# Four attention layers in one kernel: context pieces first in the queue, layer weights behind units 4 and 5

### Which function is being tuned?

```python
def _L0_xattn_ref(...):                      # layers 1 and 3 alike
    q, k, v = hidden @ Wq, ctx @ Wk, ctx @ Wv          # inner = 16 * 64
    logits = einsum('bhqd,bhkd->bhqk', q, k) * 64 ** -0.5
    col_bias[:, token_indices_A] = -20 * (1 - mask_A)   # set, B after A
    col_bias[:, token_indices_B] = -20 * (1 - mask_B)
    out = softmax(logits + col_bias) @ v
    return out @ Wo + bo + hidden
def _L2_xattn_ref(...):
    q = rmsnorm(x) * norm_w @ wq                         # k, v: 4 heads of 16
    return x + (softmax(q k / 4) @ v) @ wo
x = _L0(x); x = _L1(x); x = _L2(x); x = _L3(x)
```

### What was edited?

The masks and the token indices, until now two transfers of ScalarE's queue, become the first 116 columns of the first context piece, and that piece leads the queue. Unit 0's keys and the first value piece stand ahead of the first queries (`FIRST = 3`). VectorE and ScalarE split the context at the start, and the second warm-up is left out. The value weights of unit 0 come ahead of x with the first query weights, unit 1's weights ahead of the rest of the query weights. The weights of layers 1 and 2 move behind units 4 and 5, the residual rows behind unit 4. The fill pieces, the places of the queries and the engine that scales the first layer's even heads are set anew.

```diff
-WARM_UP, WARM_UP_AGAIN = 5, 1
+MASKS_TOKENS = S + 4
+WARM_UP = 5
 FILL = (
-    {"queries": "2120", "scores": "20000000", "transpose": "12111211", "attend": "10011010", "output": "01010011", "turn": "1"},
-    {"queries": "0110", "scores": "00000020", "transpose": "21000000", "attend": "21102010", "output": "01001000", "keys2": "0", "turn": "1"},
-    {"queries2": "10", "scores": "01112000", "transpose": "00001010", "attend": "00001000", "output": "0001", "turn": "1"},
-    {"queries": "0010", "scores": "00000000", "transpose": "10100000", "attend": "00100100", "output": "00010000"},
+    {"queries": "4010", "scores": "00000000", "transpose": "11111111", "attend": "11002101", "output": "01000001", "turn": "2"},
+    {"queries": "1010", "scores": "01130001", "transpose": "00200000", "attend": "01010010", "output": "01101000", "keys2": "0", "turn": "1"},
+    {"queries2": "10", "scores": "01111000", "transpose": "00011010", "attend": "00001000", "output": "0001", "turn": "1"},
+    {"queries": "0010", "scores": "00000001", "transpose": "10000000", "attend": "10100100", "output": "00000000"},
 )
+FIRST = 3
-QUERY_SLOTS = ((-1, -1, 0), (-1, 0, 1), (0,), (-1, 0, 2))
+QUERY_SLOTS = ((-1, 0, 0), (-1, 0, 2), (0,), (-1, 0, 3))
-NORM = (("act","dve"),("dve","pool"),("dve","pool"),("dve","dve"))
+NORM = (("dve","pool"),("dve","pool"),("dve","pool"),("dve","dve"))
...
+    steps.extend(fill[:FIRST])
+    del fill[:FIRST]
...
+            sp.dma_start(first_flat[:, 0:MASKS_TOKENS + TP + QW], io["first"]).then_inc(sems["dma_ctx0"], 16)
+            for c in range(1, CTC):
+                sp.dma_start(first[:, c], io["ctxT_wk"][c - 1]).then_inc(sems[f"dma_ctx{c}"], 16)
+            sp.dma_start(wv_raw[0][:], io["wv"][0]).then_inc(sems["dma_wv0"], 16)
             sp.dma_start(x_wq[:, 0, :, 0:S + first_quarter], io["xT_wq"]).then_inc(sems["dma_x_wq"], 16)
-            for c in range(CTC):
-                sp.dma_start(first[:, c], io["ctxT_wk"][c]).then_inc(sems[f"dma_ctx{c}"], 16)
-            sp.dma_start(wv_raw[0][:], io["wv"][0]).then_inc(sems["dma_wv0"], 16)
+            unit_weights(1)
             sp.dma_start(wq[:, 0, :, first_quarter:], io["wq"][0][:, :, first_quarter:]).then_inc(sems["dma_wq0"], 16)
-            unit_weights(1)
             sp.dma_start(wo[:, 0], io["wo"][0]).then_inc(sems["dma_wo0"], 16)
-            sp.dma_start(rows_in[:], io["rows"]).then_inc(sems["dma_rows"], 16)
             unit_weights(2)
             unit_weights(3)
             sp.dma_start(wk2_raw[:], io["wk2"]).then_inc(sems["dma_wk2"], 16)
+            unit_weights(4)
+            sp.dma_start(rows_in[:], io["rows"]).then_inc(sems["dma_rows"], 16)
+            unit_weights(5)
+            layer_weights(1)
             sp.dma_start(wq2[:], io["wq2"]).then_inc(sems["dma_wq2"], 16)
             sp.dma_start(wo2[:], io["wo2"]).then_inc(sems["dma_wo2"], 16)
-            layer_weights(1)
-            for u in range(4, 2 * QUARTERS):
-                unit_weights(u)
+            unit_weights(6)
+            unit_weights(7)
             layer_weights(2)
...
                     if step == ("queries", 0, 0):
-                        warm_up(WARM_UP_AGAIN)
                         token_bias()
...
-            act.dma_start(tok_i[:], io["tokens"]).then_inc(sems["dma_masks"], 16)
-            act.dma_start(masks[:], io["masks"]).then_inc(sems["dma_masks"], 16)
+            split_context()
...
                     if step == ("queries", 0, 0):
                         token_bias(0)
-                        split_context()
+                    elif step == ("keys", 0, 1):
                         split_values_weights(0)
-                        token_bias(1)
-                        token_bias(2)
...
                     elif step == ("values", 0, 2):
                         split_values_weights(1)
+                        token_bias(1)
+                        token_bias(2)
...
             token_bias()
+            split_context()
...
-                    if step == ("queries", 0, 0):
-                        split_context()
+                    if step == ("keys", 0, 1):
                         split_first_weights()
...
-                if step == ("values", 3, 0):
+                if step == ("attend", PAIRS - 3):
                     pool.wait_ge(sems["dma_rows"], 16)
                     base(0, x_in)
+                if step == ("values", 3, 0):
```

More of the change, by code:

```diff
@@ L198, in split @@
             return [sb(name + "_hi", shape, F32R), sb(name + "_lo", shape, F32R)]
-        first = sb("first", [P, CTC, TP + QW])
+        first_flat = sb("first", [P, MASKS_TOKENS + CTC * (TP + QW)])
+        first = first_flat[:, MASKS_TOKENS:].rearrange("p (c w) -> p c w", c=CTC)
         ctx_raw, wk_first = first[:, :, 0:TP], first[:, :, TP:]
@@ L225, in program @@
         x_in, norm_w = rows_in[:, 0:C], rows_in[:, 4 * C:5 * C]
-        masks = sb("masks", [BIAS_ROWS, S])
+        masks = first_flat[0:BIAS_ROWS, 0:S]
         bo = [rows_in[:, (1 + i) * C:(2 + i) * C] for i in range(3)]
@@ L235, in program @@
         no_bias = sb("no_bias", [S, T])
-        tok_i = sb("tok_i", [BIAS_ROWS, 4], I32)
+        tok_i = first_flat[0:BIAS_ROWS, S:MASKS_TOKENS].bitcast(I32)
         tok = sb("tok", [BIAS_ROWS, 4])
@@ L257, in program @@
         BIAS_BANKS = (*ps_t, ps_pv)
-        names = """dma_masks dma_rows dma_ctx0 dma_ctx1 dma_ctx2 dma_ctx3 dma_x_wq dma_wk0 dma_wk1 dma_wv0 dma_wv1 dma_wq0 dma_wq1 dma_wo0 dma_wo1
+        names = """dma_rows dma_ctx0 dma_ctx1 dma_ctx2 dma_ctx3 dma_x_wq dma_wk0 dma_wk1 dma_wv0 dma_wv1 dma_wq0 dma_wq1 dma_wo0 dma_wo1
             dma_wk2 dma_wq2 dma_wo2 dma_out
@@ L839, in token_bias @@
             def token_bias():
-                dve.wait_ge(sems["dma_masks"], 32)
+                dve.wait_ge(sems["dma_ctx0"], 16)
                 dve.wait_ge(sems["pool_const"], 3)
-                step_done(nc.vector.tensor_copy(tok[:], tok_i[:]))
+                step_done(nc.vector.tensor_copy(tok[:], tok_i))
                 step_done(nc.vector.tensor_scalar(wrap[:], tok[:], 0.0, float(T), ALU.is_lt, ALU.mult))
@@ L852, in token_bias @@
                 nc.vector.tensor_scalar(one_hot, col, own, None, ALU.is_equal).then_inc(sems["dve_step"], 1)
-                nc.vector.tensor_scalar(gain_hi, masks[:], 1.0, SUPPRESS, ALU.subtract, ALU.mult).then_inc(sems["dve_step"], 1)
+                nc.vector.tensor_scalar(gain_hi, masks, 1.0, SUPPRESS, ALU.subtract, ALU.mult).then_inc(sems["dve_step"], 1)
                 steps[0] += 2
-                step_done(nc.vector.tensor_scalar(gain, masks[:], 1.0, SUPPRESS, ALU.subtract, ALU.mult))
+                step_done(nc.vector.tensor_scalar(gain, masks, 1.0, SUPPRESS, ALU.subtract, ALU.mult))
                 nc.vector.scalar_tensor_tensor(gain_parts, gain_hi.bitcast(F32), is_low[0:BIAS_ROWS], gain, ALU.mult, ALU.subtract).then_inc(sems["dve_bias"], 1)
             token_bias()
+            split_context()
             scored = None
@@ L978, in bias_rows @@
                 masks[32 * i + 16 * part + k] = mask_a if k < 2 else mask_b
-    return {"tokens": tokens, "masks": masks}
+    return np.concatenate([masks, tokens.view(np.float32)], axis=1)
 def kernel(**inputs):
@@ L1001 @@
                                     .transpose(0, 2, 3, 1, 4).reshape(P, REP, C)),
-        **bias_rows([[a[l + "token_indices_" + m] for m in "AB"] for l in big], a["mask_S_fk1"], a["mask_S_fk0"]),
     }
     per_row = np.concatenate([a[l + "bo"] for l in big] + [a["L2_xattn_norm_w"]])
+    masks_tokens = bias_rows([[a[l + "token_indices_" + m] for m in "AB"] for l in big], a["mask_S_fk1"], a["mask_S_fk0"])
     per_core = []
     for b in range(CORES):
+        first = np.zeros((P, MASKS_TOKENS), f32)
+        first[0:BIAS_ROWS] = masks_tokens
         ctxT_wk = np.zeros((CTC, P, TP + QW), f32)
@@ L1011 @@
         xT_wq = np.concatenate([chunk_rows(a["x"][b].T), shared["wq"][0, :, :, 0:QW]], axis=2)
-        per_core.append({**shared, "ctxT_wk": ctxT_wk, "xT_wq": xT_wq, "rows": np.ascontiguousarray(rows)})
+        per_core.append({**shared, "ctxT_wk": ctxT_wk[1:], "first": np.concatenate([first, ctxT_wk[0]], axis=1), "xT_wq": xT_wq, "rows": np.ascontiguousarray(rows)})
     nc = bacc.Bacc("TRN2", target_bir_lowering=False, num_devices=CORES)
```

### What does the profiler show before the change?

How to read it: one execution, slowest core, us unless ns; L and a number is a source line. 1 busy time by engine, 2 the same in 40 slices (tenths; PEclk the granted TensorE clock), 3 DMA queues, 4 the chain that set the end, 5 groups by cost and what they waited for, 6 DMA issues and landing times.

```text
span 225.7 us, 4287 instructions; the slowest of 8 cores (220.9 to 225.7 us)
## 1 busy us (share of the span) xinstructions
PE 213.1 (94%) x1493; PEld 189.6 (84%) x1493; DVE 151.6 (67%) x468; ACT 129.7 (57%) x331; POOL 83.0 (37%) x118
## 2 busy tenths in 40 slices
PE   4799999987999999999999998899999999999994
PEld 3549999876998999999888897879988888888892
DVE  0453478746757652865978786478898637988881
ACT  2263598734659332667647575557876624746650
POOL 2032749612075640166946652312857110000000
PEclk9999999997999999999999999999999999999999
DMA  5999979993020376002530322000000000000000
GB/s 78 285 289 319 285 187 283 308 342 107 3 94 0 97 286 270 4 0 93 170 111 1 96 93 93 0 4 0 0 3 0 1 3 0 1 3 0 3 0 20
DMA packets 8260, 22.20 MB, mean 98 GB/s; under 512 B 848, under 2 KB 3776, under 8 KB 7856
## 3 DMA queue, kind: packets, MB, share of 16 engines
q1 hardware_dynamic: 8016, 21.89, 31.4%
q10 hardware_dynamic: 224, 0.04, 0.1%
HBM read 21.82 MB, written 0.11 MB: 97 GB/s over the span
## 4 chain that ended last, share of the span: by engine, by line
PE 78%; DMA 12%; DVE 3%; issue 2%; SPq 2%; POOL 1%; ACT 1%
PE bank L378 43%; PE bank L512 10%; DMA wk_raw<-in_wk 6%; PE bank L497 6%; DMA x_wq<-in_wq 5%; PE bank L562 5%; PE bank L436 4%; PE bank L540 4%; PE bank L529 3%; PE bank L490 2%; POOL wk_lo L895 1%; SPq L347 1%; DVE probs L768 1%; PE bank L400 1%; ACT v L587 1%
## 5 line engine op out<-in xcount | busy, mean ns | idle before, releaser
L895 POOL TENSOR_TENSOR wv_lo<-wv_raw,wv_hi 128x256 fp32r<-128x256 f32 (+1 forms) x46 | 33.8, 764 | 26.6 <-ACT wv_hi L587 26.6
L895 POOL TENSOR_TENSOR wk_lo<-wk_raw,wk_hi 128x256 fp32r<-128x256 f32 (+1 forms) x45 | 33.0, 763 | 27.2 <-ACT wk_hi L587 27.2
L378 PE MATMUL bank<-wv_hi,ctxT_hi 128*125 128x256 f32 (+1 forms) x140 | 42.5, 304 | 0.1
L378 PE MATMUL bank<-wv_hi,ctxT_lo 128*125 128x256 f32 (+1 forms) x140 | 40.2, 287 | 0.0
L378 PE MATMUL bank<-wv_lo,ctxT_hi 128*125 128x256 f32 (+1 forms) x140 | 40.1, 287 | 0.0
L630 ACT ACTIVATE probs<-probs,neg_max 112x375 f32<-112x375 f32 x64 | 38.3, 607 | 0.3 <-DVE neg_max L768 0.3
L587 ACT ACTIVATE pT<-bank 125x336 fp32r<-125x336 f32 x64 | 25.4, 449 | 19.2 <-PE bank L512 18.9
L378 PE MATMUL bank<-ctxT_hi,wk_hi 128*128 128x376 f32 x92 | 32.5, 353 | 0.0
L725 DVE TENSOR_TENSOR v<-bank,v 125x256 fp32r<-125x256 f32 (+1 forms) x39 | 15.7, 408 | 23.2 <-ACT v L587 22.8
L378 PE MATMUL bank<-ctxT_lo,wk_hi 128*128 128x376 f32 x92 | 30.8, 335 | 0.0
L378 PE MATMUL bank<-ctxT_hi,wk_lo 128*128 128x376 f32 x92 | 30.7, 334 | 0.0
(11 more groups left out here) (94 smaller groups left out, 380.6 us busy)
## 6 DMA issues: line engine op xcount, KB each, us to landing
wv_raw<-in_wv SPq DMA_DIRECT2D x11, 512.0 KB, 4.6
wk_raw<-in_wk SPq DMA_DIRECT2D x11, 512.0 KB, 6.3
wo<-in_wo SPq DMA_DIRECT2D x3, 1024.0 KB, 15.4
x_wq<-in_wq SPq DMA_DIRECT2D x2, 1024.0 KB, 9.5
first<-in_ctxT_wk SPq DMA_DIRECT2D x4, 316.0 KB, 8.1
x_wq<-in_wq SPq DMA_DIRECT2D x1, 768.0 KB, 12.2
wv_raw<-in_wv_wide SPq DMA_DIRECT2D x1, 640.0 KB, 8.5
rows_in<-in_rows SPq DMA_DIRECT2D x1, 560.0 KB, 18.1
```

The costliest lines, as they stand in the source:

```text
L378: last = nc.tensor.matmul(dst, lhs(a, c), rhs(b, c), start=(i == 0), stop=(i == total - 1))
L895: return nc.gpsimd.tensor_tensor(dst, raw, hi.bitcast(F32), ALU.subtract)
```

### How fast was the old version?

| | us |
|---|---|
| time, median of 3 (lowest, highest) | 225.65 (224.69, 226.02) |
| time of the profiled execution | 227.49 |
| span of its slowest core (core 5) | 225.7 |
| spans of all cores | 220.9 to 225.7 |
| TensorE busy on core 5 | 213.1 (94%) |
| VectorE, ScalarE, GpSimd busy | 151.6, 129.7, 83.0 |

### What was expected?

TensorE, busy for 94% of the span, was taken to bound the kernel. 225.65 - 1.4 (start) - 2.2 (idle time) - 1.7 (lower clock) = 220.3 us, plus 0.4 for small waits, gave 220.7 us, range 218.3 to 224.0.

### Did it help?

New time over old: 0.9873, so faster.

The changed kernel takes 222.7 us (median of 4, 222.6 to 223.57) where the kernel before takes 225.56; the ratio is 0.9873, with a 95% interval of 0.9834 to 0.9911. Such cores have a mean span of 219.7 us after the change (all 32 of the four executions) and 222.0 us before (99 cores on one chip, 50 on another). A time is some 1.8 us above the slowest core's span.

What follows compares the result with a forecast made beforehand.

Steps and rivals of the forecast that it cites:

- TensorE bounds the kernel: Whole kernel: TensorE is busy for 94% of the span; only its waits, lower clock or dropped work can pay.
- The start: Before the first keys: context piece leads the queue, keys begin near 7.1 instead of 10.11 us; gain 1.4 us.
- The stall behind unit 4: Before the attend at 52.13 us: late key weights idle TensorE 2.23 us, clock 0.88; gains 2.2 and 1.7 us.
- The queue's move: SyncE's queue: layer weights placed behind units 4 and 5 remove the idle time (2.2 us) and clock loss (1.7 us).
- small waits that moved pieces may open: Wherever fill pieces moved: small waits may open elsewhere; 0.4 us added back to the time.
- The way to the other side: Layer 1's late query weights stall TensorE some 4 us, start's gain lost; about 227 us; slower by over 0.5%: 0.08.

### Why was the prediction right in its direction and 2 us too low?

The forecast was 220.7 us, the measured time is 222.7 us: faster, as said, but 2.9 us instead of 4.9. The main cause of the gain is the earlier start with layer 0's new order. With the queue's move undone in the changed kernel, the cores at full clock (those that kept a granted TensorE clock of at least 0.9975) still had a mean span of 219.5 us, against 222.0 before the change and 219.7 with all of it. With layer 1's old order of pieces put back it was 218.1 us, so the new one gives back 1.25 us. From 222.0 to 218.1 are 3.9 us; less the 0.75 us that the queue's move is worth by itself on the kernel before, the start and layer 0's order bring 3.1 us.

The traces agree. The end of layer 0 lies at 73.5 us in the mean of eight cores, against 78.5 us with the queue's move alone; less 1.43 us for the one value piece that now comes later, this is 3.5 us, and the mean core of the execution with the 78.5 us took 221.75 us, 0.5 us more than the 221.2 us of all ten. The lead is made in the first 26 us: from there to the end of layer 0 TensorE is busy for 51.00 of 51 us on every core with the queue's move alone, and for 45.8 to 46.0 of 46 us after the change. The parts of the start were not run apart, nor were the new orders of layers 2 and 3; layer 3 takes 41.2 us before and after.

The gain is shown for one chip. On another the changed kernel had a granted clock of 0.81 on two to six cores and took 238.35 us against 226.15; the forecast has no term for that.

- **TensorE bounds the kernel, and only its waits and its lower clock can pay.** This held: it is busy for 96% of the span after.
- **The start: the keys were to begin near 7.1 us, and 1.4 us of gain were kept.** The mechanism held, the term was mis-sized: 3.1 us, including what layer 0's order adds, which was not run apart from the start. The first piece landed earlier than the old first transfer, so the keys begin at 4.3 to 5.0 us on the eight cores instead of 8.7 to 10.1 us.
- **The stall behind unit 4: 2.2 us of idle time and 1.7 us of lower clock were taken off.** This is the step that failed. Both were read from the slowest core of a profiled execution of 227.49 us and taken off a median of 225.65 us, which holds less of them: in that execution the wait was 0.3 to 2.3 us from core to core, and only two cores had the clock of 0.88 there. With the queue's move alone on the kernel before, the wait was gone on every core, and that was worth 1.5 us of time (0.7 to 2.2 by the interval of the ratio) and 0.75 us on the mean core, not 3.9.
- **The queue's move was named as what removes the stall.** In the changed kernel it isn't needed: with the layers' weights put back ahead of unit 4, the cores at full clock stayed at a mean of 219.5 us, and the split of unit 4's key weights waited for no transfer. Those weights were asked for 4.2 us earlier (24.42 against 28.60 us), and the residual rows stand behind unit 4; which of the two suffices was not tried.
- **0.4 us were added for small waits that moved pieces may open.** It was 1.4 us by the traces, from the end of layer 0 to that of layer 2, and 1.25 us by the run with layer 1's old order. In layer 1 VectorE's scaling of the probabilities of one pair took 3.06 us instead of 0.42, while GpSimd made four weight subtractions in a row, and TensorE waited 0.85 us for the keys behind it. A scaling held as long in layer 0 cost TensorE at most 0.2 us. With the one of layer 1 on ScalarE the wait was gone and the mean core at full clock 1.0 us faster (218.4 against 219.4 us); with layer 1's old order of pieces 1.25 us (218.1). About 0.2 us of it remain unexplained.
- **The way to the other side, layer 1's query weights arriving too late, did not occur:** TensorE waits for no query weights after the change.

So the sum was too hopeful by 2.4 us on the stall and 0.9 on the moved pieces, and too cautious by 1.7 on the start. That the forecast came within 2.0 us is in part luck: these errors offset one another. They add up to 1.6 of the 2.0 us; 0.4 us are not accounted for. Some of the terms are of a mean core, while the time is that of the slowest of eight.

### What carries over to other kernels?

Take a wait off the time of the execution in which it was read, or off the mean of the cores, not off another median: a wait that differs from core to core is worth less on the slowest of eight than its longest row says. When pieces of work are put elsewhere to fill an engine, look at what the helpers do at that moment, and at whether the bottleneck needs the held result soon: here a new order in layer 1 brought one scaling of VectorE into a run of GpSimd's subtractions and cost 1.0 us, where the earlier start had brought 3.1. And when two edits remove the same wait, only one of them is worth it; undo each by itself before counting both.

### What did the runs show of the hardware?

- **GpSimd's subtractions can hold up VectorE's scaling.** The scaling whose record begins at 99.74 us ended at 102.80 us, behind the fourth of four GpSimd instructions (99.79 to 102.58); when it began, the last of four earlier ones (97.01 to 99.83) was still running. Another, in layer 0, began 0.11 us behind the first of four such subtractions (36.70 against 36.59 us) and took 2.94 us; on core 5 the same scaling began 0.10 us behind the first of the four (35.58 against 35.48 us) and took only 0.90 us. A VectorE subtraction with one operand in PSUM ran amid such a run in 0.55 us, its usual time. The Trainium skill, page SBUF — State Buffer, section "Who interferes with whom", says that a `tensor_scalar` in a mode with two ports shares a port pair with GpSimd that is locked for a whole instruction, while an instruction with at most one SBUF input outside those modes doesn't contend. The traces agree with who blocks whom; in which mode the scaling ran, no run here shows. They differ in how long: the wait mostly lasted through four instructions of 0.7 us, on core 5 in layer 0 only about one.
- **The first transfer.** The first context piece, issued at 0.74 us, landed 4.11 us later on core 1; x with the query weights, of about the same size (368 KB, against 374) and issued at the same time in the kernel before, took 6.3 us on core 5 and let TensorE start only at 7.09 us. Two transfers of ScalarE's queue ran beside the latter; what made the difference wasn't tried.
- **A granted clock of 0.81, below the upper level of 2.4 GHz and above the lower of 1.2.** On two chips all 28 executions with the changed start had it (24 of the three variants and, on one of the chips, four of the changed kernel itself), on two to eight cores, always both cores of a pair (0 and 1, 2 and 3, and so on). Of 20 executions of the kernel before on these chips one had cores so low, of the ten with the queue's move alone none, and none of four of the changed kernel on the first chip. Where the stretch was read, it set in between 11 and 15 us, while TensorE worked through the first keys, values and queries, and ended near 175 us. The Trainium skill, page TensorE: Matmul & The Clock Gate, section "Seeing it yourself", tells of a peak-current limiter that takes a die to 13/16 of the clock; the step agrees, the extent doesn't, as in many executions one pair of a die showed it while the other pair stood at 1.00. What of the start brings it on, and what sets these chips apart from the first, wasn't tried. On the one such chip where the changed kernel itself was timed, it outweighs the gain (238.35 against 226.15 us).
